# Seven staging places, routing on raw logits and later final sums in a two-layer attention and mixture-of-experts kernel

## The chip, the cores and the metric

The kernel runs on one core of one Trainium2 chip. The metric is device time in microseconds of one launch; the runs of a kernel are summed up by their median. Engine names: PE is TensorE (matmuls and transposes), DVE is VectorE, ACT is ScalarE, POOL is GpSimd, SP is SyncE, which here only issues transfers (DMAs) and waits.

## What is computed

Two layers, each a cross attention and a feed-forward block, on x of 4 x 512 rows of 512 numbers, all float32. The change is in the feed-forward block, whose reference is, shortened:

```
logits = x @ gate_weight.T                      # 2048 rows, 8 experts
scores = softmax(logits); topk_w, topk_idx = top_k(scores, 2)
y = sum over the two chosen experts e of
    topk_w * (silu(x @ gate[e].T) * (x @ up[e].T)) @ down[e].T
y = y + (silu(x @ shared_gate.T) * (x @ shared_up.T)) @ shared_down.T
```

Every expert has an inner width of 352, the shared one of 704. The block's output is added to the residual x.

## The kernel before

Each layer runs three blocks one after another: the attention's preparation, the attention, and `feed_forward`, to which the change is confined. Products are made of three matmuls each (`matmul3`: high by high, high by low, low by high), since a float32 operand is split into a high part (ACT copies and rounds it) and a low part (DVE or POOL subtract).

**The stream of steps.** The feed-forward block is one stream of 71 steps; a step takes 128 rows through one weight set: transposes of the rows (`m_xt_ps`), gate and up products (`m_gu_ps`), silu on ACT, the product on DVE (`m_hidden`), its transposes (`m_ht_ps`), and the down products (`m_y_ps`). Steps 0 to 15 (`NT` = 16) take the 16 row tiles through the first half of the shared expert and make the router's logits on the way. Steps 16 to 25 (`STEP_F` = 16, `AHEAD` = 10) take tiles 0 to 9 through the shared expert's second half. Steps 26 to 64 (`STEP_E` = 26) are 39 blocks of rows sorted by expert, each with its own weights. Steps 65 to 70 (`STEP_L` = 65) take tiles 10 to 15 through the shared expert's second half, and the tokens' final sums are made beside them.

**Order.** Every engine runs its own hand-written list, in order, and engines meet at semaphores. PE in step n: first quarter of gate and up of n+1, transposes of the hidden rows of n, row transposes of n+2, the rest of gate and up of n+1, down products of n. DVE in step n: low part of the hidden rows of n, low part of rows n+2, product of n+1, low parts of the down weights, router work, result of n. SP in step n: `load_rows(n + 3)` (once the transposes of rows n+1 are made, as there are two buffers), weight loads (`weights`), then it waits for the result of step n, stores it and loads the residual of step n+2.

**The router** (`route_shift` at line 1585 to `route_blocks` at 1638, on DVE) makes, from step 15 on, a softmax, two choices per token by maximum and code (`choose`), counts per expert by prefix sums, ranks by three matmuls on PE in step 17 (`RANK_STEP`), and from them each token's two places in the sorted list (`m_slot`).

**The scatter.** POOL waits for `m_slot` and then issues 32 indirect transfers, two a tile, that write the rows of all 16 tiles to their sorted places in `sorted_rows`. Their source is `staged`, four tiles in SBUF; tiles 0 to 3 are loaded in step 1, and later ones by SP (`load_staged`, line 1276), two before and two after the result of steps 19, 20 and 21, each after the scatter of the tile that had its place. When all are written, POOL loads the first two sorted tiles (line 1760), which PE transposes in step 24. In step 19 SP also loads the last expert's weights into the slot whose weights served the shared expert's second half.

**The end.** From step 65 on POOL gathers for each tile the two experts' rows of each token (line 1770, ten buffers, `ROWS`), in the order of `GATHERS`. DVE sums: `last_result(n)` (line 1662) for the tile of step n, with two weighted additions and one of the shared part, and `late_result(f)` (line 1672) for tiles 0 to 9, whose shared part was stored earlier (two of them in each of steps 66 to 70). The late tiles' stored parts come in by `load_late` (line 1304), eight before step 64's store and two later. The order is `last_result(n)`, then the two late tiles of step n; in step 70 the late tiles come first.

## Time and profile before

| | us |
|---|---|
| three runs, median (lowest to highest) | 1975.29 (1974.58 to 1979.39) |
| the profiled execution, its own time | 1980.19 |
| its span, first to last instruction | 1978.5 |
| PE busy | 1760.0 (89%) |
| DVE busy | 1227.7 (62%) |
| ACT busy | 864.1 (44%) |
| POOL busy | 699.2 (35%) |

The profile is one execution, recorded by the hardware: start and duration of each instruction and the semaphore that released it, landing times of transfers, and the clock granted to PE as a share of its full speed (0.949 in the mean). Busy shares are means over stages with different limits. `m_` names belong to the feed-forward block of either layer; the first one's steps lie between 372 and 890 us of the span, the second one's between 1457 and 1975.

### The profile page before, as it was taken

To read this page: it belongs to the slowest core of one execution; us is meant where nothing else is said; L and a number is where in the kernel's file an instruction comes from. 1 tells how busy PE (TensorE), PEld (TensorE's weight loads), DVE (VectorE), ACT (ScalarE), POOL (GpSimd) and SP (SyncE) were. 2 spreads that over 40 slices of the span, in tenths; PEclk is the share of its full clock that TensorE was granted. 3 is DMA by queue.
4 is the path that set the end of the run, shared out by engine and by line. 5 is a ranking of instruction groups with operands and counts; after the bars stand their busy time and mean duration, and the time that the engine had idled before them with its cause. 6 is when DMAs were issued, how large, how long until landed. Compare 5 with 4: busy or idle time off the path is not lost. (4 is left out here: it accounts for less than half of the span.)

```text
span 1978.5 us, 27774 instructions
## 1 busy us (share of the span) xinstructions
PE 1760.0 (89%) x9014; PEld 1524.5 (77%) x9014; DVE 1227.7 (62%) x1819; ACT 864.1 (44%) x1405; POOL 699.2 (35%) x491
## 2 busy tenths in 40 slices
PE   7859998799799999965968999999779969999996
PEld 5548786698689999954647888888679869999985
DVE  2269995335368989763646555555333526989866
ACT  1223331223169999711233232232122316999970
POOL 0033441100545555460016353544210054555545
PEclk9979999899989999977989999999889999999997
DMA  8965541676832232487872313220078593223248
GB/s 272 283 216 173 193 155 64 238 276 212 314 125 80 76 129 76 135 287 286 237 203 77 127 43 106 75 74 27 32 246 286 188 334 109 77 94 111 86 136 279
DMA packets 187779, 323.29 MB, mean 163 GB/s; under 512 B 16578, under 2 KB 68418, under 8 KB 185346
## 3 DMA queue, kind: packets, MB, share of 16 engines
q1 hardware_dynamic: 143170, 270.29, 40.5%
q0 software_dynamic: 10688, 34.61, 5.0%
q10 hardware_dynamic: 33792, 16.78, 2.9%
q8 instruction: 67, 1.10, 0.2%
q14 instruction: 62, 0.51, 0.1%
HBM read 201.82 MB, written 119.80 MB: 163 GB/s over the span
## 5 line engine op out<-in xcount | busy, mean ns | idle before, releaser
L1730 POOL TENSOR_TENSOR m_gu_lo<-m_w_gu,m_gu_hi 128x704 fp32r<-128x704 f32 x168 | 291.0, 1733 | 476.3 <-ACT m_gu_hi L1467 476.3
L97 PE MATMUL m_gu_ps<-m_gu_hi,m_xT 128*128 128x352 f32 (+1 forms) x1136 | 385.2, 339 | 6.7 <-POOL m_gu_lo L1730 6.7
L98 PE MATMUL m_gu_ps<-m_gu_lo,m_xT 128*128 128x352 f32 (+1 forms) x1136 | 373.4, 329 | 0.0
L99 PE MATMUL m_gu_ps<-m_gu_hi,m_xT_lo 128*128 128x352 f32 (+1 forms) x1136 | 372.8, 328 | 0.0
L1467 ACT ACTIVATE m_gu_hi<-m_w_gu 128x704 fp32r (+1 forms) x336 | 265.5, 792 | 33.0 <-PE m_gu_ps L99 20.5
L1552 DVE TENSOR_TENSOR m_gu_lo<-m_w_gu,m_gu_hi 128x704 fp32r<-128x704 f32 x168 | 228.5, 1361 | 35.1 <-ACT m_gu_hi L1467 34.9
L97 PEld LDWEIGHTS m_gu_ps<-m_gu_hi,m_xT 128*128 128x128 f32 x1136 | 219.6, 193 | 13.0 <-issue 7.4
L98 PEld LDWEIGHTS m_gu_ps<-m_gu_lo,m_xT 128*128 128x128 f32 x1136 | 219.6, 193 | 5.5
L99 PEld LDWEIGHTS m_gu_ps<-m_gu_hi,m_xT_lo 128*128 128x128 f32 x1136 | 218.8, 193 | 0.0
L97 PE MATMUL m_y_ps<-m_d_hi,m_hT 128*128 128x512 f32 x426 | 170.9, 401 | 22.5 <-DVE m_hT_lo L1570 22.5
L98 PE MATMUL m_y_ps<-m_d_lo,m_hT 128*128 128x512 f32 x426 | 169.1, 397 | 0.0
L99 PE MATMUL m_y_ps<-m_d_hi,m_hT_lo 128*128 128x512 f32 x426 | 168.9, 396 | 0.0
L1560 DVE TENSOR_TENSOR m_d_lo<-m_w_d,m_d_hi 128x512 fp32r<-128x512 f32 x252 | 158.6, 680 | 2.5 <-ACT m_d_hi L1475 2.5
L1377 PE MATMUL m_xt_ps<-all_ident,m_src 128*128 128x128 f32 x568 | 91.1, 285 | 70.0 <-DMA m_src<-xn 68.5
L1566 DVE TENSOR_TENSOR m_hidden<-m_act_gate,m_gu_ps 128x352 f32<-128x352 f32 x142 | 72.6, 512 | 123.8 <-ACT m_act_gate L1485 123.8
L1475 ACT ACTIVATE m_d_hi<-m_w_d 128x512 fp32r (+1 forms) x252 | 141.2, 622 | 12.7 <-issue 4.6
L1490 ACT ACTIVATE m_hT<-m_ht_ps 128x384 fp32r<-128x384 f32 x142 | 68.3, 481 | 169.8 <-PE m_ht_ps L1412 156.9
L1540 DVE TENSOR_TENSOR m_xT_lo<-m_xt_ps,m_xT 128x512 fp32r<-128x512 f32 x142 | 97.0, 683 | 65.8 <-ACT m_xT L1455 65.4
L1377 PEld LDWEIGHTS m_xt_ps<-all_ident,m_src 128*128 128x128 f32 x568 | 68.1, 146 | 75.9 <-DMA m_src<-xn 55.7
L1455 ACT ACTIVATE m_xT<-m_xt_ps 128x512 fp32r<-128x512 f32 x142 | 83.4, 587 | 95.9 <-PE m_xt_ps L1377 95.4
L1570 DVE TENSOR_TENSOR m_hT_lo<-m_ht_ps,m_hT 128x384 fp32r<-128x384 f32 x142 | 79.2, 557 | 70.3 <-ACT m_hT L1490 69.1
L97 PE MATMUL t_s_ps<-t_a_hi,t_x_hi 128*128 128x512 f32 x256 | 105.8, 413 | 10.6 <-DVE t_z L825 4.5
(170 smaller groups left out, 3479.8 us busy)
## 6 DMA issues: line engine op xcount, KB each, us to landing
m_w_gu<-in_gu SPq DMA_DIRECT2D x18, 1408.0 KB, 7.7
expert_rows<-m_y SPq DMA_DIRECT2D x78, 256.0 KB, 2.0
m_src<-sorted_rows SPq DMA_DIRECT2D x74, 256.0 KB, 2.7
v<-p_v_st SPq DMA_DIRECT2D x64, 256.0 KB, 4.0
a<-p_a_st ACTq DMA_DIRECT2D x64, 256.0 KB, 5.3
a_raw<-a SPq DMA_DIRECT2D x32, 512.0 KB, 6.4
v_raw<-v SPq DMA_DIRECT2D x32, 512.0 KB, 8.0
m_src<-xn SPq DMA_DIRECT2D x64, 256.0 KB, 4.7
```

The costliest lines, as they stand in the source:

```text
L97: pe.matmul(out, hi_w, hi_x, start=start, stop=False)
L98: pe.matmul(out, hi_w, lo_x, start=False, stop=False)
L99: return pe.matmul(out, lo_w, hi_x, start=False, stop=stop)
L1377: mm = pe.transpose(xt_ps[:, c, :], src[:, m % 2, c * P:(c + 1) * P], ident[:])
L1455: act.activation(xT[:, m % 2], xt_ps[:], ACT.Copy).then_inc(s_xT, 1)
L1467: act.activation(gu_hi[:, c, :, 0:F], raw_gu(expert(v), c), ACT.Copy).then_inc(s_guhi, 1)
L1475: act.activation(d_hi[:, j], raw_d(expert(v), j), ACT.Copy).then_inc(s_dhi, 1)
L1540: dve.tensor_tensor(xT_lo[:, m % 2], xt_ps[:], xT[:, m % 2].bitcast(F32), ALU.subtract).then_inc(s_xTl, 1)
L1552: dve.tensor_tensor(gu_lo[:, c, :, 0:F], raw_gu(e, c), gu_hi[:, c, :, 0:F].bitcast(F32), ALU.subtract).then_inc(s_gulo[1], 1)
L1560: dve.tensor_tensor(d_lo[:, j], raw_d(e, j), d_hi[:, j].bitcast(F32), ALU.subtract).then_inc(s_dlo, 1)
L1570: dve.tensor_tensor(hT_lo[:], ht_ps[:, 0:FC], hT[:].bitcast(F32), ALU.subtract).then_inc(s_hTl, 1)
L1730: pool.tensor_tensor(gu_lo[:, c, :, 0:F], raw_gu(e, c), gu_hi[:, c, :, 0:F].bitcast(F32), ALU.subtract).then_inc(s_gulo[0], 1)
```

## The change

Three things in `feed_forward`. First, the scatter has seven source places: the four of `staged` and three chunks of the down-weight slot of the last expert (`LENT`). Tiles 4 to 6 are loaded at the end of step 16, the others at the ends of steps 19 to 22 (`STAGE_AT`), after the residual load. The last expert's down weights follow at the end of step 23, with a POOL memset of the slot's overlap after the scatter. Second, experts are chosen on the logits themselves; the router's pieces are cut so that part stands before the product of a step and part after; the softmax weights of the two chosen experts are made in step 18, where their readiness is also what releases `s_blocks`. Third, the final sum of step n is made in DVE's step n+1, ahead of the late tiles; the late tiles' loads are spread, two at the end of each of steps 64 to 68. SP's order otherwise stays: in step n it loads rows n+3, then waits for the result of step n.

```diff
 FIRST_SLOT, SECOND_SLOT, LAST_SLOT = E - 2, E - 1, 0
 STAGED = 4
+LENT = 3
...
-GATHERS = [m for n in range(STEP_L, STEPS) for m in (
-    (*late_tiles(n), tile_at(n)) if n == STEPS - 1 else (tile_at(n), *late_tiles(n)))]
+def combined_at(n):
+
+    last = (tile_at(n),) if n == STEPS - 1 else ()
+    return (tile_at(n - 1), *late_tiles(n), *last) if n > STEP_L else ()
+
+
+STAGE_AT = {NT: (4, 5, 6), RANK_STEP + 2: (7, 8), RANK_STEP + 3: (9, 10, 11), RANK_STEP + 4: (12, 13),
+            RANK_STEP + 5: (14, 15)}
+GATHERS = [m for n in range(STEP_L, STEPS) for m in combined_at(n)]
...
+        places = [(i, staged[:, i]) for i in range(STAGED)] + [
+            (STAGED + i, w_d[:, SECOND_SLOT, i]) for i in range(LENT)]
+        PLACES = STAGED + LENT
...
+        def scattered(m):
+
+            return s_scatter[m % PLACES], 32 * (m // PLACES + 1)
...
             def load_staged(m):
-                after(sp, s_scatter[m % STAGED], 32 * (m // STAGED))
-                sp.dma_start(staged[:, m % STAGED], row_tile(xn_d, m)).then_inc(s_staged[m % STAGED], 16)
+                i, place = places[m % PLACES]
+                if m >= PLACES:
+                    sp.wait_ge(*scattered(m - PLACES))
+                elif m >= STAGED:
+                    sp.wait_ge(s_dlo, 2 * FC)
+                sp.dma_start(place, row_tile(xn_d, m)).then_inc(s_staged[i], 16)
...
                 if n == RANK_STEP + 2:
-                    sp.wait_ge(s_dlo, 2 * FC)
                     sp.wait_ge(s_blocks, 1)
-                    load_expert(SECOND_SLOT)
+                    sp.dma_start(w_gu[:, SECOND_SLOT], gu[SECOND_SLOT]).then_inc(s_experts, 16)
...
-                k = n - RANK_STEP - 2
-                if 0 <= k < NT // STAGED - 1:
-                    for m in range(STAGED * (k + 1), STAGED * (k + 1) + 2):
-                        load_staged(m)
                 weights(n)
-                if n == STEP_L - 1:
-                    for f in range(FAR):
-                        load_late(f)
...
                 if n + 2 < STEPS and not routed(n + 2):
                     load_residual(n + 2)
-                if 0 <= k < NT // STAGED - 1:
-                    for m in range(STAGED * (k + 1) + 2, STAGED * (k + 2)):
-                        load_staged(m)
+                for m in STAGE_AT.get(n, ()):
+                    load_staged(m)
+                if n == STEP_E - 3:
+                    for i in range(LENT):
+                        sp.wait_ge(*scattered(PLACES + STAGED + i))
+                    load_down(SECOND_SLOT, s_lastd, SECOND_SLOT)
                 if STEP_L <= n < STEPS - 1:
                     for f in late_tiles(n):
                         store_late(f)
-                    for f in late_tiles(n):
-                        if f + FAR < AHEAD:
-                            load_late(f + FAR)
+                k = n - STEP_L + 1
+                if k >= 0:
+                    for f in range(2 * k, min(2 * k + 2, AHEAD)):
+                        load_late(f)
...
             def choose(k, scores):
-                chain(dve.tensor_reduce(weight[:, k], scores, AX, ALU.max))
-                chain(dve.tensor_tensor(equal, scores, over_experts(weight[:, k]), ALU.is_equal))
+                chain(dve.tensor_reduce(peak[:, k], scores, AX, ALU.max))
+                chain(dve.tensor_tensor(equal, scores, over_experts(peak[:, k]), ALU.is_equal))
...
+            def route_weights():
+
+                dve.wait_ge(s_exp, 2)
+                chain(dve.tensor_reduce(denom, probs, AX, ALU.add))
+                chain(dve.reciprocal(denom, denom))
+                dve.tensor_tensor(weight[:], weight[:], denom.unsqueeze(1).to_broadcast([P, 2, NT]),
+                                  ALU.mult).then_inc(s_blocks, 1)
...
                 if n + 2 < STEPS:
                     rows_low(n + 2)
+                if n == NT - 1:
+                    route_first()
+                if n == NT:
+                    route_third()
+                if n == RANK_STEP:
+                    route_counts()
                 if n + 1 < STEPS:
                     product(n + 1)
...
-                if n == NT - 1:
-                    route_shift()
                 if v_d is not None:
                     d_low(v_d)
                 if n == NT - 1:
-                    route_scores()
+                    route_second()
...
                 if n == RANK_STEP + 1:
                     route_blocks()
+                    route_weights()
                 if n < STEP_E:
                     result(n)
-                if n == STEPS - 1:
+                if n > STEP_L:
+                    last_result(n - 1)
                     for f in late_tiles(n):
                         late_result(f)
-                if n >= STEP_L:
+                if n == STEPS - 1:
                     last_result(n)
-                if n < STEPS - 1:
-                    for f in late_tiles(n):
-                        late_result(f)
...
-            for i in range(STAGED):
-                pool.wait_ge(s_scatter[i], 32 * (NT // STAGED))
+            all_scattered(pool)
+            pool.memset(w_d[0:LAP, SECOND_SLOT, FC - 1, :], 0.0).then_inc(s_lap, 1)
```

`route_first` is the first choice, `route_second` takes the chosen logit out of the second's reach and clears two borders, `route_third` is the second choice, `route_sums` the prefix sums, `route_counts` the ranks' copy and the counts, `route_slots` the places; ScalarE makes both exponentials in step 18.

## Rows read from the trace of the kernel before

**Rows 1.** Stretches: length, busy per engine, PE clock, DMA share, GB/s.
```profile
577.10:829.60 252.50, 252.50 (x1521) 238.09 (x1520) 227.42 (x304) 237.73 (x415) 127.69 (x74) 1.00 0.28 92
477.10:563.80 86.70, 65.75 (x365) 60.62 (x364) 35.04 (x84) 19.11 (x36) 35.34 (x36) 0.90 0.68 241
836.30:889.40 53.10, 36.86 (x168) 32.01 (x167) 33.90 (x50) 6.06 (x12) 32.77 (x32) 0.80 0.81 276
497.50:553.40 55.90, 37.74 (x204) 34.90 (x203) 15.08 (x27) 7.72 (x15) 30.89 (x32) 0.86 0.91 325
```
**Rows 2.** Timeline of PE, steps 16, 17, 23: start, us, instruction, idle before.
```profile
483.32 0.50 PE L97 MATMUL m_y_ps<-m_d_hi,m_hT 128*128 128x512 f32 x1 [1.45 <-DVE m_hT_lo L1570]
488.30 0.30 PE L1402 MATMUL m_ht_ps<-m_either_r,m_earlier_r 128*128 128x128 f32 x1 [1.34 <-DVE m_before_r L1615]
...
548.91 1.12 PE L1377 MATMUL m_xt_ps<-all_ident,m_src 128*128 128x128 f32 x4 [6.60 <-DMA m_src<-xn]
```
**Rows 3.** Timeline of PE in a quiet step, 65: row transposes, first down matmul.
```profile
830.75 0.60 PE L1377 MATMUL m_xt_ps<-all_ident,m_src 128*128 128x128 f32 x4
...
834.07 0.40 PE L97 MATMUL m_y_ps<-m_d_hi,m_hT 128*128 128x512 f32 x1
```
**Rows 4.** Timeline of DVE, steps 15, 17 and 18.
```profile
475.54 0.52 DVE L1566 TENSOR_TENSOR m_hidden<-m_act_gate,m_gu_ps 128x352 f32<-128x352 f32 x1 [2.06 <-ACT m_act_gate L1485]
...
495.23 0.17 DVE L1631 TENSOR_TENSOR m_w_gu<-m_w_gu 128x8 f32<-128x8 f32 x1
...
497.06 0.18 DVE L1636 CAST m_slot<-m_w_gu 128x32 int32<-128x32 f32 x1
...
501.34 0.69 DVE L1650 TENSOR_TENSOR m_y<-m_res,m_y_ps 128x512 f32<-128x512 f32 x1
```
**Rows 5.** Timeline of POOL: first and last of 32 scatters, then sorted rows.
```profile
497.54 1.12 POOL L1753 DMA_INDIRECT sorted_rows<-m_staged,m_slot  x1 [27.39 <-DVE m_slot L1636]
...
549.48 0.96 POOL L1753 DMA_INDIRECT sorted_rows<-m_staged,m_slot  x1 [0.30 <-issue]
554.05 1.16 POOL L1760 DMA_DIRECT2D m_src<-sorted_rows  x2 [3.61 <-DMA sorted_rows<-m_staged,m_slot]
```
**Rows 6.** Instructions on m_w_d, POOL: count, ns min/median/max, first and last start.
```profile
L1747 POOL MEMSET m_w_d<- x2: 514/514/515, 366.7 to 1451.5; 32x512 f32 x2
```
**Rows 7.** DMA issues in the front: count, KB each, us from issue to landing.
```profile
m_w_gu<-in_gu SPq DMA_DIRECT2D x1, 1408.0 KB, 9.7
...
m_src<-xn SPq DMA_DIRECT2D x1, 256.0 KB, 5.8
...
m_src<-sorted_rows POOLq DMA_DIRECT2D x2, 256.0 KB, 3.1
```
**Rows 8.** Timeline of PE, steps 66 and 68.
```profile
845.38 0.80 PE L97 MATMUL m_y_ps<-m_d_hi,m_hT 128*128 128x512 f32 x1 [3.86 <-DVE m_hT_lo L1570]
...
863.65 1.12 PE L1377 MATMUL m_xt_ps<-all_ident,m_src 128*128 128x128 f32 x4 [5.15 <-DMA m_src<-xn]
...
869.28 0.40 PE L97 MATMUL m_y_ps<-m_d_hi,m_hT 128*128 128x512 f32 x1
```
**Rows 9.** Timeline of DVE in the end: first sum, product of step 69, last sum.
```profile
842.57 0.78 DVE L1656 SCALAR_TENSOR_TENSOR m_w_d<-m_w_gu,m_weight,m_res 128x512 f32<-128x512 f32 x1 [7.28 <-DMA m_w_gu<-expert_rows,m_slot]
...
869.98 0.52 DVE L1566 TENSOR_TENSOR m_hidden<-m_act_gate,m_gu_ps 128x352 f32<-128x352 f32 x1 [3.86 <-ACT m_act_gate L1485]
...
888.69 0.69 DVE L1670 TENSOR_TENSOR m_y<-m_w_d,m_y_ps 128x512 f32<-128x512 f32 x1
```
**Rows 10.** Timeline of SP's issues in the end.
```profile
844.89 0.34 SPq L1339 DMA_DIRECT2D x<-m_y  x1
...
855.20 1.25 SPq L1259 DMA_DIRECT2D m_src<-xn  x1
```
**Rows 11.** DMA issues in the end, loads of rows 69 and 70 alone.
```profile
m_src<-xn SPq DMA_DIRECT2D x1, 256.0 KB, 5.6
...
m_src<-xn SPq DMA_DIRECT2D x1, 256.0 KB, 8.4
```

More of the change, by code:

```diff
@@ L1116, in feed_forward @@
         rest = temporary(E)
-        ends = [temporary(E) for _ in range(3)]
+        ends = [temporary(GL + E) for _ in range(4)]
         slot_f = temporary(2, NT)
@@ L1139, in feed_forward @@
         s_store = [sem(f"store{i}") for i in range(2)]
-        s_staged = [sem(f"staged{i}") for i in range(STAGED)]
-        s_scatter = [sem(f"scatter{i}") for i in range(STAGED)]
+        s_staged = [sem(f"staged{i}") for i in range(STAGED + LENT)]
+        s_scatter = [sem(f"scatter{i}") for i in range(STAGED + LENT)]
+        s_lastd = sem("lastd")
         s_rawgu = [sem(f"rawgu{c}") for c in range(KC)]
@@ L1212, in rows_loaded, with all_scattered @@
             return s_src[n % 2], 16 * (n // 2 + (1 if n < STEP_E else 0))
+        def scattered(m):
+            return s_scatter[m % PLACES], 32 * (m // PLACES + 1)
+        def all_scattered(eng):
+            for m in range(NT - PLACES, NT):
+                eng.wait_ge(*scattered(m))
         class Expert:
@@ L1241, in weights_loaded @@
             elif v == 2 and what == 0:
-                eng.wait_ge(s_experts, 48 * E)
+                eng.wait_ge(s_experts, 48 * (E - 1) + 16)
+            elif v == 2 and what == "d":
+                eng.wait_ge(s_lap, 3)
+                eng.wait_ge(s_lastd, 32)
             elif v == LAST_V and what == 0:
@@ L1638, in route_blocks @@
             def route_blocks():
-                chain(dve.tensor_tensor(past[0:1], ends[2][0:1, :].unsqueeze(1).to_broadcast([1, MAX_BLOCKS, E]),
+                chain(dve.tensor_tensor(past[0:1], ends[3][0:1, GL:].unsqueeze(1).to_broadcast([1, MAX_BLOCKS, E]),
                                         block_start[:].unsqueeze(2).to_broadcast([1, MAX_BLOCKS, E]), ALU.is_le))
@@ L1750, in _ @@
             for m in range(NT):
-                pool.wait_ge(s_staged[m % STAGED], 16 * (m // STAGED + 1))
+                i, place = places[m % PLACES]
+                pool.wait_ge(s_staged[i], 16 * (m // PLACES + 1))
                 for k in range(2):
                     pool.indirect_dma_start(out=sorted_d, out_offset=bass.IndirectOffsetOnAxis(
-                        ap=slot[:, k, m:m + 1], axis=0), in_=staged[:, m % STAGED], in_offset=None).then_inc(
-                            s_scatter[m % STAGED], 16)
-            for i in range(STAGED):
-                pool.wait_ge(s_scatter[i], 32 * (NT // STAGED))
+                        ap=slot[:, k, m:m + 1], axis=0), in_=place, in_offset=None).then_inc(
+                            s_scatter[i], 16)
+            all_scattered(pool)
+            pool.memset(w_d[0:LAP, SECOND_SLOT, FC - 1, :], 0.0).then_inc(s_lap, 1)
             for n in range(STEP_E, STEP_E + 2):
```

60 lines of the change are left out of this document (32 added, 28 removed).

## The prediction

> **What bounds the kernel now.** I read the table of stretches first [rows 1], cut where a step's last down-projection matmul ends. The 38 steps 27 to 64 take 252.5 us, 6.645 us each, with TensorE busy from end to end: nothing in the change touches what sets that pace. Two other stretches of each feed-forward block are longer than their matmuls. From the end of step 15 to the end of step 24 (I call it the front) nine steps take 86.7 us where nine quiet ones take 59.8: 26.9 us too many. From the end of step 65 to the last sum (the end) 53.1 us pass, at a mean granted clock of 0.80. The second layer repeats the first within 0.5 us in both, so everything below is worked out for the first layer and doubled.
>
> Then the waits. In the front TensorE stands before the transposes of rows that have not landed, 6.60 us the longest shown, and twice for a long VectorE chain, 1.45 and 1.34 us [rows 2]. In the end it stands 3.86 us for a VectorE held by the gathered rows and 5.15 us for rows 70 [rows 8]. After a long wait it also runs slower: from the transposes to the first down matmul a quiet step takes 3.3 us [rows 3], the step after the 5.15 us wait 5.6 us [rows 8], 2.3 us more.
>
> Three places of a quiet step are needed below, counted from its start, the end of the step before, 829.6 us here [rows 3]: its transposes begin at 1.15 us, its gate and up products end at 4.5, and VectorE's product, which follows them by 1.2 us, ends at 5.7.
>
> **The front, part by part.** Time is counted from the end of step 15, 477.1 us. The scatter's first issue is at 20.4, its last ends at 73.3 (550.44 us); its 32 issues are 1.26 us apart (0.96 and 0.30), 40.4 us in all, and so GpSimd stood idle 12.5 us in between; the first sorted rows are asked for 3.6 us after the last issue and land 3.1 us later, at 80.0 [rows 5, 7].
>
> *Routing moved to the raw logits.* VectorE has 2.06 us idle before its product in a step [rows 4]. The first choice, five operations at 0.32 us, is 1.6 us and fits. The third piece, 1.9 us, starts 0.8 us later and pushes its product back by 0.8; the product has some 2 us before TensorE wants it. So the two VectorE waits go: step 16 returns 1.45 us and about 0.5 of slow restart, step 17 1.34; the rank matmuls stay, 0.6 us. Without that cover each piece would cost its own 1.6 to 1.9 us. Moving the exponentials off step 15 also lets the down weights' split start at once. Of the slot chain, 2.0 us still follow the product [rows 4]; steps 16 and 17 end at 6.65 and 13.9, the product ends 1.0 us before that, so the slots are there at 14.9 and the scatter starts at 15.2: 5.2 us earlier.
>
> *Weights made later.* Step 18's VectorE chain gets two more tensor operations, a wait for ScalarE's two exponentials and three more: about 2 us by the 0.3 us of such operations. Queued behind is that step's result, at 501.34 now, 0.4 us after the step [rows 4]; SyncE waits for it before it asks for rows 22. That load, 5.8 us in a crowd [rows 7], comes 1 to 2 us late in step 20. It costs nothing in the end, because the sorted rows are later still; it would cost its 1 to 2 us if they weren't.
>
> *Seven places.* Tiles 4 to 6 are there at the start, so 14 issues run without a wait, until 32.9. Tiles 7 and 8 are asked for after the result of step 19 (28.5), and in the queue stand behind the last expert's gate and up weights, asked for at 25.1 and 9.7 us under way [rows 7]: 34.8, then a store, a residual and the tile at 0.8 to 0.9 us each (0.26 MB at the 325 GB/s of the front [rows 1] are 0.8), 37.4. GpSimd is idle 4.5 us. Tiles 12 to 15 follow a step's end at a time and cost about 3 us more. So the last issue ends at 15.2 + 40.4 + 7.5 = 63.1. Then 3.6 us, the new memset of 0.5 [rows 6] and 3.1: sorted rows at 70.3, where a step without a wait would have wanted them near 60. TensorE stands some 10 us there, restarts slowly (5.6), and ends step 24 2.2 us after that: 78.1 instead of 86.7, a gain of **8.6 us**. Bounds: if nothing held GpSimd but the order in which tiles are asked for, tiles 14 and 15 leave SyncE at 49, land 5.8 later, scatter 5.1, and with the same 7.2 the rows are there at 67 less the 1 or so by which an uncrowded load is quicker: gain 13. If the transfers set the time, see the first rival: 6.
>
> The last expert's down weights, moved to the end of step 23, stand behind waits for tiles 11 to 13 and before no load of rows that is wanted soon; they are read two steps later, so I cost them at nothing, or 2 us on the last scatters if they crowd them.
>
> The Trainium skill (DMA: Bandwidth & Descriptors, Issuing engines are not separate DMA queues) speaks against this part: all queues run on the same 16 engines, so more places buy only issue time. Its Specifications put one core's share of HBM at about 358 GB/s; by that, an estimate, the front would gain 10 to 11 us. The trace moved 325 GB/s there with the engines 0.91 busy [rows 1], which agrees.
>
> **The end, part by part.** Time is counted from the end of step 65, 836.3 us.
>
> *What goes.* Step 66 no longer waits for the first gathered rows, so it takes 6.65 us instead of 13.3. The eight late residual loads no longer stand before the last expert store; the gathers start about 4 us earlier, which the path below doesn't need.
>
> *What comes.* The sum of step n now stands in VectorE's step n+1, behind the product of step n+2. SyncE waits for that sum before it stores it, and only then starts its next step, whose first act is the load of rows n+4. That load used to be asked for about a step earlier. In numbers: in step 66 the product ends at 5.7; the sum of step 65 takes 2.3 us (842.57 to the store at 844.89 [rows 9, 10]) and is there at 8.0. SyncE issues store, residual, two late loads and then rows 69, at 0.4 to 0.5 us each: 9.9. Such a load took 5.6 us with two ahead of it and 8.4 with six [rows 11]; with four I take 7.0, so the rows are there at 16.9. TensorE wants them at 6.65 + 1.15 = 7.8 and stands 9 us. It restarts slowly: products end at 16.9 + 5.6 = 22.5, VectorE's at 23.7, the sum of step 66 at 26.0. Now SyncE has store, residual, two late stores, two late loads, and rows 70 as seventh, issued at 28.7. The nearest row is 8.4, with the same seven spread over 4.8 us; here they come within 2.7, so I take 9.3 (5.6 to 10.7): rows 70 at 38.0. Now TensorE takes them at 27.35 (863.65 us [rows 8]). That is 10.7 us later.
>
> From there to the last sum now: VectorE's product of step 69 ends 6.8 us after those transposes begin (870.5), and 18.9 us later the last sum ends (889.38) [rows 9]. The first stays; the second gets one more sum, 2.3, and loses a wait of 0.6: 20.6. So the end is at 38.0 + 6.8 + 20.6 = 65.4 instead of 53.1: a loss of **12.3 us**. Bounds: with rows 69 at 5.6 and rows 70 at 5.6 us 15.5 and 33: loss 7.5; with 8.4 and 10.7 it is 15.
>
> **Sum.** 12.3 - 8.6 = 3.7 us a layer, 7.4 in both. The profiled execution took 1980.19 us; it would become 1987.6. The median of the runs shown lies 4.9 us below it, so I forecast 1983 us, slower by 0.4%. A measurement of this kernel tells a change of about 0.3%, 5.9 us, from none.
>
> **Rivals.**
> 1. *The front is bound by the transfers themselves.* 55.9 us at 325 GB/s are 18.2 MB [rows 1]; three tiles of 0.26 MB are now loaded before. 17.4 MB at the same rate take 53.5 us from 15.2, and with 4.2 us more the rows are there at 73: gain 6, sum +12.6, 1988 us. For it: 0.91 busy. Against it: 12.5 us of GpSimd idle, which are a matter of order. Chance 0.2; it is inside my range. The Trainium skill's rule of the 16 shared engines, named above, is this rival's mechanism.
> 2. *The crowd is thinner* (the other side). With the eight late loads spread out and three tiles early, transfers in line follow each other at 0.8 us, not at the twice that which the gathers beside them leave. Then GpSimd is never starved, gain 13, and rows 69 and 70 land 5.6 us after issue, loss 7.5: -11 us in both layers, 1964 us. It decides from where a load of rows in the end takes under 6 us and sorted rows land before 67. Against it: the gathers keep their pace until about 39, through both loads. Chance 0.15.
> 3. *The two cancel.* Transfers half as crowded as I take them: gain 10.5 in the front, loss 10 in the end, within 5 us in both layers, 1975 us. For it: the sizes of gain and loss are close and each is uncertain by some 3 us. Chance 0.29.
>
> My forecast holds 0.36. Slower is 0.36 + 0.2 = 0.56, same 0.29, faster 0.15. The bounds of the parts, 6 to 13 and 7.5 to 15, together give -11 to +18 us; I take 1965 to 1995.
>
> **What would show it.** Right: the first scatter issue near 15 us after step 15 and no VectorE wait in steps 16 and 17; a wait of about 10 us for the first sorted rows where there is none now; step 66 without a wait, then two waits of 8 us or more for rows 69 and 70, each load issued within 3 us after a final sum. Wrong: loads of rows 69 and 70 that land before TensorE asks, or a last sum earlier than 53 us after step 65; sorted rows before 67 or after 73 us; a longer quiet step.

## The result, and the profile after

| | us |
|---|---|
| before, in the same session, median of 4 runs | 1977.34 (1974.58 to 1982.99) |
| after, median of 4 runs | 2002.92 (1994.54 to 2008.79) |
| ratio, 95% interval | 1.0122 (1.0079 to 1.0166) |
| forecast, range | 1983 (1965 to 1995) |

The change made the kernel slower by 1.2%, 25.6 us by the medians. The sign was forecast; the time lies above the range.

The profiled execution after took 1994.54 us, the fastest of the four; a second profiled one (experiment 1) took 2003.59. Both are read here. First the stretches after, cut as in [rows 1] (length, busy per engine, PE clock, DMA share, GB/s): 38 quiet steps, the front and the end of the first layer, then those of the second.

```profile
571.89:824.43 252.54, 252.54 (x1522) 238.28 (x1521) 227.75 (x304) 237.61 (x415) 128.38 (x75) 1.00 0.28 90
474.96:558.56 83.60, 65.72 (x366) 61.34 (x365) 33.08 (x83) 20.22 (x36) 35.90 (x37) 0.88 0.71 251
831.07:894.85 63.78, 35.50 (x169) 31.79 (x167) 34.22 (x50) 6.05 (x12) 30.04 (x30) 0.77 0.75 250
1565.52:1650.03 84.51, 66.94 (x365) 62.42 (x364) 33.09 (x83) 20.27 (x36) 35.95 (x37) 0.88 0.71 247
1922.55:1988.89 66.34, 34.58 (x168) 30.58 (x167) 34.24 (x50) 6.05 (x12) 30.00 (x30) 0.79 0.73 241
```

The quiet steps are as they were. The front went from 86.7 and 86.4 us to 83.6 and 84.5, a gain of 3.1 and 1.9 where 8.6 a layer was forecast. The end went from 53.1 in both layers to 63.8 and 66.3, a loss of 10.7 and 13.2 where 12.3 was forecast. The same four stretches in the second profiled execution:

```profile
474.65:558.96 84.31, 65.90 (x365) 61.16 (x364) 33.20 (x83) 20.12 (x36) 35.87 (x37) 0.88 0.71 248
831.48:899.30 67.82, 35.22 (x169) 31.21 (x167) 34.22 (x50) 6.05 (x12) 30.60 (x30) 0.75 0.70 235
1574.90:1657.62 82.72, 66.17 (x366) 61.71 (x365) 33.07 (x83) 20.21 (x36) 35.95 (x37) 0.90 0.70 252
1930.15:1997.91 67.76, 36.10 (x168) 32.11 (x167) 34.22 (x50) 6.04 (x12) 30.64 (x30) 0.73 0.70 235
```

Its fronts gain 2.4 and 3.7 us, its ends lose 14.7 twice: 29.4 - 6.1 = 23.3 us, and its own time lies 23.4 above that of the profiled execution before (2003.59 - 1980.19). So here the two stretches account for all of it, and that is partly luck: what lies outside them, ahead of the end of step 15, is 2.4 us shorter than before in the first layer and 2.4 longer in the second. In the first profile it is shorter in both, by 2.1 and 2.5 us, so that the 23.9 - 5.0 = 18.9 us of the two stretches show as 14.35 in its own time (1994.54 - 1980.19).

Where TensorE stands now: its timeline in steps 16, 21, 24, 67 and 68 of the first layer (start, us, instruction, idle before and what ended it), which answers to [rows 2, 8].

```profile
476.40 0.66 PE L1402 MATMUL m_xt_ps<-all_ident,m_src 128*128 128x128 f32 x4 [0.15 <-DMA m_src<-xn]
...
515.14 1.12 PE L1402 MATMUL m_xt_ps<-all_ident,m_src 128*128 128x128 f32 x4 [4.96 <-DMA m_src<-xn]
...
551.03 1.11 PE L1402 MATMUL m_xt_ps<-all_ident,m_src 128*128 128x128 f32 x4 [12.38 <-DMA m_src<-sorted_rows]
...
848.05 1.12 PE L1402 MATMUL m_xt_ps<-all_ident,m_src 128*128 128x128 f32 x4 [9.04 <-DMA m_src<-xn]
...
866.96 1.12 PE L1402 MATMUL m_xt_ps<-all_ident,m_src 128*128 128x128 f32 x4 [10.13 <-DMA m_src<-xn]
```

The two VectorE waits of steps 16 and 17 are gone. The wait for the first sorted rows is there, 12.38 us. So are the waits for rows 69 and 70, 9.04 and 10.13. Not foreseen is 4.96 us in step 21, for rows 23.

GpSimd between the scatters (the first, those behind a wait, the last, and the memset), which answers to [rows 5]:

```profile
490.24 1.12 POOL L1794 DMA_INDIRECT sorted_rows<-m_staged,m_slot  x1 [22.18 <-DVE m_slot L1662]
...
513.93 0.95 POOL L1794 DMA_INDIRECT sorted_rows<-m_staged,m_slot  x1 [6.10 <-DMA m_staged<-xn]
...
530.08 0.96 POOL L1794 DMA_INDIRECT sorted_rows<-m_w_d,m_slot  x1 [3.82 <-DMA m_w_d<-xn]
...
537.98 0.96 POOL L1794 DMA_INDIRECT sorted_rows<-m_staged,m_slot  x1 [3.15 <-DMA m_staged<-xn]
...
541.78 0.96 POOL L1794 DMA_INDIRECT sorted_rows<-m_staged,m_slot  x1 [0.30 <-issue]
547.56 0.51 POOL L1798 MEMSET m_w_d<- 32x512 f32 x1 [4.83 <-DMA sorted_rows<-m_staged,m_slot]
```

The scatter starts 15.3 us after step 15, as forecast. Then GpSimd waits before tile 7 (6.10), tile 12 (3.82) and tile 14 (3.15). The 0.30 that every issue has taken off each, this is 12.2 us of idle time: as much as the 12.5 before, where 7.5 was forecast. From the last issue's end to the last landing 4.8 us pass, 3.6 before. This last figure varies most: in the second layer it is 5.3 after and 2.7 before, in the second profile 6.0 and 2.9.

SyncE's issues, in the front and then in the end (as [rows 10]):

```profile
499.51 0.44 SPq L1324 DMA_DIRECT2D m_w_gu<-in_gu  x1
...
503.95 1.24 SPq L1307 DMA_DIRECT2D m_staged<-xn  x2
505.24 0.52 SPq L1284 DMA_DIRECT2D m_src<-xn  x1
...
525.24 0.95 SPq L1307 DMA_DIRECT2D m_w_d<-xn  x2
...
531.77 1.26 SPq L1307 DMA_DIRECT2D m_staged<-xn  x2
...
840.86 0.46 SPq L1284 DMA_DIRECT2D m_src<-xn  x1
...
859.85 0.54 SPq L1284 DMA_DIRECT2D m_src<-xn  x1
```

The issues of 499 and 505 us by size and time to landing (KB each, us), as in [rows 7]:

```profile
m_w_gu<-in_gu SPq DMA_DIRECT2D x1, 1408.0 KB, 8.8
...
m_staged<-xn SPq DMA_DIRECT2D x1, 256.0 KB, 9.8
m_src<-xn SPq DMA_DIRECT2D x1, 256.0 KB, 9.9
```

One chain is to be seen in these. The weights are asked for at 499.51, tiles 7 and 8 and rows 23 behind them; rows 23 take 9.9 us, TensorE waits for them in step 21, so that step's result is late, and only behind that result does SyncE ask for tiles 12 and 13 (525.24), and behind the next one for 14 and 15 (531.77). By these issue times the 4.96 us that TensorE lost on rows are handed on to GpSimd, whose waits before tiles 12 and 14 are 3.82 and 3.15; experiment 5 puts this reading to a test.

### The profile page after: what moved, and what is told of

Its sections match the earlier page's. It is cut to its first block and busy times, and to the rows that moved or that the text cites. A ratio compares the mean times of both kernels' runs of the same rounds, so it can differ in the third digit from the quotient of the medians.

```text
span 1992.8 us, 27930 instructions
## 1 busy us (share of the span) xinstructions
PE 1754.1 (88%) x9014; PEld 1523.8 (76%) x9014; DVE 1226.9 (62%) x1819; ACT 865.1 (43%) x1407; POOL 698.3 (35%) x493
## 5 line engine op out<-in xcount | busy, mean ns | idle before, releaser
L1578 DVE TENSOR_TENSOR m_gu_lo<-m_w_gu,m_gu_hi 128x704 fp32r<-128x704 f32 x168 | 227.6, 1355 | 60.0 <-ACT m_gu_hi L1492 59.6
```

The source lines that it names most:

```text
L1578: dve.tensor_tensor(gu_lo[:, c, :, 0:F], raw_gu(e, c), gu_hi[:, c, :, 0:F].bitcast(F32), ALU.subtract).then_inc(s_gulo[1], 1)
```

## The experiments

Fifteen experiments were run, each against runs of the kernel before on the same chip; the ratio is to those. The front and the end are from each one's profiled execution, first and second layer; before has 86.7, 86.4 and 53.1, 53.1.

| | what it is | median us | ratio (95%) | front | end |
|---|---|---|---|---|---|
| 1 | after, again | 2004.68 | 1.0133 (1.0112 to 1.0155) | 84.3, 82.7 | 67.8, 67.8 |
| 2 | before + later sums | 2006.73 | 1.014 (1.0118 to 1.0162) | 85.7, 85.4 | 64.3, 68.0 |
| 3 | before + front's parts | 1978.08 | 0.9995 (0.9977 to 1.0013) | 84.5, 85.4 | 53.7, 52.9 |
| 4 | after + rows ahead | 1971.59 | 0.9955 (0.994 to 0.9971) | 83.1, 84.6 | 50.3, 50.7 |
| 5 | 3 + weights later | 1969.23 | 0.9959 (0.9943 to 0.9974) | 80.3, 79.8 | 51.6, 52.5 |
| 6 | 3 with four places | 1975.05 | 0.9988 (0.9971 to 1.0004) | 80.9, 87.0 | 52.1, 51.9 |
| 7 | 4 + late loads in step 63 | 1967.86 | 0.9938 (0.9921 to 0.9955) | 83.2, 86.2 | 48.3, 47.0 |
| 8 | 7 + weights later | 1956.62 | 0.9884 (0.9865 to 0.9903) | 82.5, 80.6 | 49.0, 47.9 |
| 9 | before + weights at 22 | 1978.94 | 0.9997 (0.998 to 1.0014) | 87.4, 85.9 | 52.8, 51.9 |
| 10 | before + rows ahead | 1971.88 | 0.996 (0.9945 to 0.9974) | 85.8, 84.9 | 50.7, 50.6 |
| 11 | 8 + tiles a step earlier | 1953.92 | 0.9871 (0.985 to 0.9891) | 78.7, 78.0 | 48.1, 46.8 |
| 12 | 10 + late loads in step 63 | 1965.76 | 0.9928 (0.9905 to 0.9951) | 86.0, 86.3 | 46.6, 46.4 |
| 13 | before + weights at 21 | 1983.03 | 1.0018 (1.0007 to 1.0028) | 90.3, 88.3 | 52.5, 53.1 |
| 14 | 11 + down weights last | 1955.87 | 0.9881 (0.9852 to 0.9909) | 76.2, 81.0 | 47.7, 47.3 |
| 15 | 11 with the old sums | 1954.37 | 0.9881 (0.9861 to 0.9902) | 78.9, 78.1 | 46.3, 46.8 |

**1. The changed kernel again**, unchanged.

> The changed kernel once more, for a second trace and a narrower interval. Theory: the loss stands in the end of each block (63.8 and 66.3 us in the first trace against 53.1 before), where the loads of rows 69 and 70 are asked for behind a final sum, and the front returns only 2 to 3 us a layer. Then the time is 14 to 26 us above before, and a trace of a slower execution has its extra microseconds in the end or in the front, not in the quiet steps, which stay at 6.645 us. Rival: the extra time of the slower executions is outside the changed stretches (attention, preparation); then both ends stay within 1 us of 63.8 and 66.3.

Measured 1.0133, so the result repeats; its stretches are shown above. Its profiled execution took 9.1 us more than the first: the ends took 5.5 more, the fronts 1.1 less, and 4.7 lie outside both. So theory and rival each have about half of the spread.

**2. The later sums alone**, on the kernel before, with the order of gathers and the spread late loads that belong to them.

```diff
+                if n > STEP_L:
+                    last_result(n - 1)
                     for f in late_tiles(n):
                         late_result(f)
...
-                if n == STEP_L - 1:
-                    for f in range(FAR):
-                        load_late(f)
...
+                k = n - STEP_L + 1
+                if k >= 0:
+                    for f in range(2 * k, min(2 * k + 2, AHEAD)):
+                        load_late(f)
```

> Only the third part of the change: final sums a step later, late loads spread; router and staging as before. Theory: the end grows by 10 to 13 us a layer, front unchanged at 86.5, time +20 to +26 us. Rival, that the loss comes from the front's part or from both together: the end alone costs less than 10 us in both layers.

Measured 1.014, with ends of 64.3 and 68.0 us: this part alone costs as much as the whole change.

**3. The front's parts alone**: the changed kernel with the edit of experiment 2 undone.

> Only the first two parts: seven places and the router on logits; the end as before. Theory: the front takes 82 to 85 us instead of 86.5, the end 53, time 4 to 8 us below before. Rival 1 (front bound by its transfers, gain 6 a layer): -12 us. Rival 2, that the front is no shorter on most executions: within 3 us of before.

Measured 0.9995 (0.9977 to 1.0013): no gain that shows. In its trace the fronts are 2.2 and 1.0 us shorter than before. This is the step of the prediction that failed, and the experiments on the front below are about it.

**4. Rows 69 and 70 asked for ahead of the wait for a sum.** The changed kernel with

```diff
-                if n + 3 < STEPS and n + 3 not in (STEP_E, STEP_E + 1):
+                if n + 3 < STEPS and n + 3 not in (STEP_E, STEP_E + 1) and n <= STEP_L:
                     load_rows(n + 3)
+                if STEP_L <= n < STEPS - 4:
+                    load_rows(n + 4)
```

> The changed kernel with the loads of rows 69 and 70 asked for in steps 65 and 66 before SyncE waits for the final sum, nothing else. Theory: the two waits of 9 to 12 us go, steps 66 to 68 take near 6.65 us, and the end is then bound by VectorE's sums and the gathers at 44 to 48 us, 6 or more below before; time 15 to 25 us below before. Rival, that a row load is slow there because the gathers crowd the transfers, wherever it is asked for: TensorE still waits 4 us or more for rows 69 and 70 and the end stays above 53 us.

Measured 0.9955: of the change's 1.3% loss all is gone, and 0.45% more. So the loss was these loads' place behind SyncE's wait. The gain is smaller than expected, with ends of 50.3 and 50.7 us. The end, all of it and 11.6 us of its later part:

```profile
834.92:885.21 50.29, 33.28 (x169) 29.01 (x167) 34.30 (x50) 6.06 (x12) 31.86 (x30) 0.82 0.89 314
867.50:879.10 11.60, 4.49 (x12) 2.87 (x10) 5.95 (x9) 0.49 (x1) 6.30 (x7) 0.63 1.02 395
```

The transfers now fill it: 0.89 of the 16 engines in the mean, where the changed kernel had 0.75, and 395 GB/s at the close. In step 70 TensorE waits 7.11 us for VectorE:

```profile
874.92 0.79 PE L97 MATMUL m_y_ps<-m_d_hi,m_hT 128*128 128x512 f32 x1 [7.11 <-DVE m_hT_lo L1598]
```

**5. The last expert's gate and up weights later**, on experiment 3:

```diff
                 if n == RANK_STEP + 2:
-                    sp.wait_ge(s_blocks, 1)
-                    sp.dma_start(w_gu[:, SECOND_SLOT], gu[SECOND_SLOT]).then_inc(s_experts, 16)
...
                 for m in STAGE_AT.get(n, ()):
                     load_staged(m)
+                if n == RANK_STEP + 5:
+                    sp.wait_ge(s_blocks, 1)
+                    sp.dma_start(w_gu[:, SECOND_SLOT], gu[SECOND_SLOT]).then_inc(s_experts, 16)
```

> The parts on the front alone (the end as in the kernel before, 1978 us), with one load moved: the last expert's gate and up weights (8.8 us under way in the trace after) are asked for at the end of step 22, behind tiles 14 and 15, and no longer in step 19 ahead of tiles 7 and 8 and of rows 23. Theory (the order of the requests took the gain): step 21's wait of 4 to 6 us for rows 23 goes, GpSimd's idle time between the scatters falls from 13 us to about 7, the first sorted rows land near 70 us after the end of step 15 in place of 76 to 78, and the stretch from step 15 to step 24 takes 78 to 80 us in place of 84.5 to 85.4: 5 to 6 us a layer, about 1967 us. Rival (the transfers set the time, whatever their order): the weights now compete with the last scatters and the sorted rows, the wait moves from rows 23 to the sorted rows or to the split of these weights, the stretch stays within 1.5 us of 85, and the time is 1975 to 1982 us.

Measured 0.9959, and fronts of 80.3 and 79.8 us: some 4 to 5.5 us a layer less than in experiment 3 by one load's place, as the first theory said. GpSimd in experiment 3, before tile 7 and before the memset, and then here, before tiles 7, 9, 12 and 14 and before the memset:

```profile
520.08 0.96 POOL L1799 DMA_INDIRECT sorted_rows<-m_staged,m_slot  x1 [6.78 <-DMA m_staged<-xn]
...
553.44 0.51 POOL L1803 MEMSET m_w_d<- 32x512 f32 x1 [6.35 <-DMA sorted_rows<-m_staged,m_slot]
```
```profile
512.00 0.96 POOL L1798 DMA_INDIRECT sorted_rows<-m_staged,m_slot  x1 [2.51 <-DMA m_staged<-xn]
517.93 0.96 POOL L1798 DMA_INDIRECT sorted_rows<-m_staged,m_slot  x1 [1.18 <-DMA m_staged<-xn]
530.08 0.96 POOL L1798 DMA_INDIRECT sorted_rows<-m_w_d,m_slot  x1 [4.86 <-DMA m_w_d<-xn]
535.43 0.96 POOL L1798 DMA_INDIRECT sorted_rows<-m_staged,m_slot  x1 [0.60 <-DMA m_staged<-xn]
545.75 0.51 POOL L1802 MEMSET m_w_d<- 32x512 f32 x1 [5.56 <-DMA sorted_rows<-m_staged,m_slot]
```

The wait before tile 7 fell from 6.78 to 2.51, and all of GpSimd's idle time between the scatters from 11.1 to 8.0 us (second layer: 12.5 to 8.4). TensorE's wait for rows 23 fell from 4.77 to 2.49 (6.19 to 1.40). With it the requests behind a step's result moved: counted from the end of step 15, tiles 14 and 15 are asked for at 53.4 instead of 56.0, and the last issue ends at 63.7 instead of 66.4. That is the chain described above. From last issue to last landing 5.6 and 4.8 us pass, 6.4 in both layers of experiment 3, so the weights beside the last scatters did not lengthen that here. The sorted rows are taken at 72.8 and 72.1, not near 70 as expected.

**6. Four places instead of seven**, on experiment 3 (`LENT = 0`, tiles 4 to 6 asked for at the end of step 18).

> The parts on the front alone, with four places for the staged tiles in place of seven: tiles 4 to 6 are asked for at the end of step 18 in place of step 16, the other requests where the change puts them. Theory (what arrives late for GpSimd are the tiles from 7 on, in a crowd that the early scatters themselves make): the early places move idle time only, GpSimd stands in front of tile 4 instead of tile 7, and the stretch from step 15 to step 24 grows by 0 to 2 us a layer: 1976 to 1984 us. Rival (the three places save their issue time): the stretch grows by 4 us or more a layer, 1986 us or more.

Measured 0.9988 (0.9971 to 1.0004), not slower than with seven. The three places bring nothing that shows: where GpSimd in experiment 3 idles 6.5 us before tile 7, here it idles 2.9 before tile 4 and 5.3 before tile 7 (first layer). The two fronts differ by 6 us between the layers (80.9 and 87.0), so a trace of one layer is not enough here.

**7. The late residual loads in step 63**, on experiment 4:

```diff
+                if n == STEP_L - 2:
+                    for f in range(FAR):
+                        load_late(f)
...
-                k = n - STEP_L + 1
-                if k >= 0:
-                    for f in range(2 * k, min(2 * k + 2, AHEAD)):
+                if n == STEP_L + 3:
+                    for f in range(FAR, AHEAD):
                         load_late(f)
```

> The changed kernel with rows 69 and 70 asked for ahead (1971.6 us), and with the first eight late residual loads asked for together in step 63, where TensorE waits for nothing, in place of two a step in the end. Theory (the end, 50.3 us at 315 GB/s, is now full of transfers): 8 x 0.26 MB are 2.1 MB less there, at 380 GB/s 5.5 us, so the end takes about 45 us in place of 50.5 and the time is 1960 to 1964 us. Rival (VectorE's 34 us of sums and the chain of the last three steps set the end): 0 to 2 us a layer, 1968 to 1972 us.

Measured 0.9938, ends 48.3 and 47.0: 2 to 3.7 us a layer, between the two theories, since 45 was not reached.

**8. Experiments 5 and 7 together.**

> The changed kernel with all three moves: rows 69 and 70 ahead, the late residual loads in step 63, the last expert's gate and up weights at the end of step 22. If the moves are independent, each gives what it gives alone: by the theories of the two other runs some 1950 us; by their rivals 1968 to 1972 us. A sum that falls short of the parts by more than 5 us would show that one move's gain is taken by the other's transfers, which is not expected, because the two stretches lie 270 us apart.

Measured 0.9884. The moves add up: 0.9938 and another 0.0036 from the front (0.9995 to 0.9959) would be 0.9902, inside the interval.

**9. The weights later, without the change**: on the kernel before, the last expert's gate, up and down weights asked for at the end of step 22 in place of step 19.

> The kernel before with one load moved and nothing else of the change: the last expert's weights (gate, up and down) are asked for at the end of step 22 in place of step 19. Theory (the order of that load is what the front was waiting for, and the earlier scatter and the three places bring little): step 21's wait of 7 us shrinks to 2 to 4, the first sorted rows land near 75 us after the end of step 15 in place of 80, the stretch from step 15 to step 24 takes 81 to 83 us in place of 86.5, and the time is 1967 to 1972 us, no more than 4 us behind the parts on the front with the same move (1969.2 us). Rival (the change's early scatter is what lets the move pay): under 2 us a layer, 1975 to 1979 us.

Measured 0.9997 (0.998 to 1.0014): the theory, that the order alone was what held the front, is wrong as far as this load goes. The close of the scatter there:

```profile
546.08 0.96 POOL L1752 DMA_INDIRECT sorted_rows<-m_staged,m_slot  x1 [0.30 <-issue]
554.80 1.16 POOL L1759 DMA_DIRECT2D m_src<-sorted_rows  x2 [7.76 <-DMA sorted_rows<-m_staged,m_slot]
```

GpSimd ends its last issue 68.4 us after step 15, five earlier than before, and then the scatters need 7.76 us to land in place of 3.61 [rows 5]: the weights, asked for at 543.3, are in the same transfers' way. The second layer has 7.83; with the weights in step 19 the old front has 2.6 to 3.6 in all eight layers of four kernels (before and experiments 2, 10 and 12). Sorted rows at 79.9, as before.

**10. Rows 69 and 70 ahead, without the change**: the edit of experiment 4 on the kernel before.

> The kernel before with rows 69 and 70 asked for one step earlier, ahead of SyncE's wait for the final sum, and the sums where they were. Theory (the later sums are needed for the gain, because with the old order VectorE stands for the gathered rows with a product queued behind it): the 5 us wait for rows 70 goes, a wait of about 4 us for VectorE stays in step 66 and a part of the rest comes back in steps 68 to 70, the end takes 49 to 51 us in place of 53, and the time is 1972 to 1976 us. Rival (the whole loss and gain of the end is the rows' place in SyncE's queue): the end takes 47 to 48.5 us as in the run with the late loads in step 63, and the time is 1966 to 1969 us.

Measured 0.996, the same as experiment 4 (0.9955). The wait for VectorE in step 66 stays, as the theory said, and yet the end is no longer:

```profile
845.13 0.80 PE L97 MATMUL m_y_ps<-m_d_hi,m_hT 128*128 128x512 f32 x1 [3.66 <-DVE m_hT_lo L1572]
```

**11. The staged tiles a step earlier**, on experiment 8:

```diff
-STAGE_AT = {NT: (4, 5, 6), RANK_STEP + 2: (7, 8), RANK_STEP + 3: (9, 10, 11), RANK_STEP + 4: (12, 13),
-            RANK_STEP + 5: (14, 15)}
+STAGE_AT = {NT: (4, 5, 6), RANK_STEP + 2: (7, 8, 9), RANK_STEP + 3: (10, 11, 12, 13), RANK_STEP + 4: (14, 15)}
```

> The version with all three moves (1956.6 us), and the staged tiles asked for a step earlier: 7 to 9 at the end of step 19, 10 to 13 of step 20, 14 and 15 of step 21. Theory (what still holds GpSimd is the end of a step that its requests ride on): its idle time between the scatters falls from about 8 us to 3 to 5, the first sorted rows land near 69 us after step 15 in place of 72 to 74, the stretch takes 77 to 79 us in place of 80.6 to 82.5, and the time is 1949 to 1953 us. Rival (the transfers set the time now): the scatters land later instead, the stretch stays within 1 us, 1955 to 1959 us.

Measured 0.9871 (0.985 to 0.9891), 1953.9 us, the fastest median of the study, with fronts of 78.7 and 78.0 us. The step from experiment 8 is inside the intervals; the trace says which way. GpSimd's idle time is 5.5 and 1.5 us, but the last landing comes 6.3 and 8.1 us after the last issue (6.5 and 5.4 in experiment 8, with 8.9 and 7.7 idle): part of what GpSimd idles less, it waits at the close.

**12. The old sums with the loads moved**: experiment 10, and the eight late loads in step 63 in place of 64.

> The kernel before with rows 69 and 70 asked for a step earlier (1971.9 us alone) and the eight late residual loads in step 63 in place of 64; the final sums stay where they were, so that it differs from the changed kernel with the same two moves (1967.9 us) by the front and the place of the sums alone. Theory (the later sums pay once the rows are there: step 66 loses its wait of 3.7 us for VectorE): here that wait stays at 2 to 4 us, the end takes 49 to 50.5 us in place of 47 to 48, and the time is 1968 to 1972 us. Rival (the sums' place is worth nothing, the end is bound by the gathers): the gathers start some 4 us earlier than in the kernel before, the wait goes, the end takes 46 to 48 us, and the time is 1962 to 1967 us.

Measured 0.9928 against experiment 7's 0.9938, ends 46.6 and 46.4. The rival was right: the place of the sums is worth nothing that shows. The wait of step 66 for VectorE fell to 0.22 and 1.68 us, as the gathers start earlier.

**13. The weights at the end of step 21**, otherwise as experiment 9.

> The kernel before with the last expert's weights (gate, up, down) asked for at the end of step 21: one step earlier than in the run that moved them to the end of step 22 and gained nothing (1978.9 us), and two later than before. Theory (there the load met the last scatters: 7.1 us from the last issue's end to the last landing where the kernel before has 2.9): asked for before the last four tiles are scattered it is through by then, the first sorted rows land near 76 us after the end of step 15 in place of 80, the stretch from step 15 to step 24 takes 82 to 84 us, and the time is 1970 to 1975 us. Rival (with the old front every place of this load costs what it saves, so that the move pays only with the early scatter): within 1.5 us of 86.5, 1976 to 1982 us.

Measured 1.0018 (1.0007 to 1.0028), fronts of 90.3 and 88.3: worse, so the theory falls here too. SyncE's issues, and TensorE in step 23:

```profile
539.52 0.39 SPq L1273 DMA_DIRECT2D m_w_gu<-in_gu  x1
539.95 0.46 SPq L1269 DMA_DIRECT2D m_w_d<-in_dn  x1
...
541.04 0.48 SPq L1259 DMA_DIRECT2D m_src<-xn  x1
```
```profile
553.12 0.69 PE L1376 MATMUL m_xt_ps<-all_ident,m_src 128*128 128x128 f32 x2 [11.06 <-DMA m_src<-xn]
```

Rows 25 stand behind the weights, take 12.0 us, and TensorE waits 11.06 for them. The sorted rows land at 78.1, 1.9 us sooner than before, and no longer matter.

**14. The last expert's down weights after all scatters**, on experiment 11 (`all_scattered(sp)` in place of the wait for three places).

> The version with all moves and earlier tiles (1953.9 us), with the last expert's down weights asked for only when all scatters have landed, not beside the last of them. Theory (these 0.7 MB hold up the last scatters): the last landing comes 1 to 3 us sooner after the last issue, the stretch from step 15 to step 24 takes 76 to 77.5 us in place of 78 to 78.7, and the time is 1950 to 1952 us. Rival (the gate and up weights in front of them are what the scatters stand behind, or the sorted rows now stand behind the down weights): no change, 1952 to 1957 us.

Measured 0.9881 (0.9852 to 0.9909), fronts of 76.2 and 81.0: no change that shows. From last issue to last landing 6.7 and 8.3 us pass, 6.3 and 8.1 in experiment 11, so the rival was right: the down weights are not what the last scatters stand behind.

**15. The best front with the old sums**: experiment 11 with the order of sums of the kernel before.

> The version with all moves and earlier tiles (1953.9 us), with the final sums back where the kernel before makes them. If the place of the sums is worth nothing, as the pair of runs without the front's moves says (1967.9 us with, 1965.8 without), the end takes 46 to 47.5 us and the time is 1950 to 1955 us; if the later sums matter once the front is short, 1956 us or more.

Measured 0.9881 (0.9861 to 0.9902) against 0.9871, ends 46.3 and 46.8 against 48.1 and 46.8. Again the later sums bring nothing.

## Why the prediction went wrong, point by point

**Right: what TensorE and VectorE do.** The first scatter issue at 15.3 (15.2 forecast), no VectorE wait in steps 16 and 17, step 66 without a wait, the quiet step unchanged.

**Right: the end, its mechanism and nearly its size.** In the first profile rows 69 are asked for at 9.8 us after step 65 (9.9) and taken at 17.0 (16.9), rows 70 asked for at 28.8 (28.7) and taken at 35.9 (38.0), and 27.9 us follow to the last sum (27.4). Experiment 2 has the whole loss, experiment 4 takes it away with the rows' place alone. In the second profile the ends are 67.8:

```profile
841.25 0.46 SPq L1284 DMA_DIRECT2D m_src<-xn  x1
...
863.43 0.48 SPq L1284 DMA_DIRECT2D m_src<-xn  x1
```
```profile
850.37 0.90 PE L1402 MATMUL m_xt_ps<-all_ident,m_src 128*128 128x128 f32 x3 [10.95 <-DMA m_src<-xn]
...
872.66 0.69 PE L1402 MATMUL m_xt_ps<-all_ident,m_src 128*128 128x128 f32 x2 [13.12 <-DMA m_src<-xn]
```

Rows 69 and 70 are under way for 9.1 and 9.2 us there, and rows 70 are asked for 3.2 us later than forecast, since rows 69 came late. The bound for rows 69 was 8.4, from a row with six ahead; it was too low. The six ends of the change's two profiles and of experiment 2 lose 10.7 to 14.9 us, 13.2 in the mean, where 12.3 was taken and 15 was the bound.

**Wrong: the front's gain of 8.6 us.** The step that failed is "the last issue ends at 15.2 + 40.4 + 7.5 = 63.1", and behind it the sorted rows at 70.3. Measured: 67.8 and 76.0 (77.4 in the second profile); rows after 73 us were one of the forecast's own signs of being wrong. Term by term in the first layer: before tile 7 GpSimd stood 5.8 us instead of 4.5; before tiles 12 to 15 6.4 instead of 3; from the last issue to the landing 4.8 instead of 3.6. Together 5.9 us, of which 5.5 show in the front's length (83.6 instead of 78.1). Of the forecast's error against the second profile (23.4 - 7.4 = 16.0 us), the two fronts make 17.2 - 6.1 = 11.1, the two ends 29.4 - 24.6 = 4.8.

Two assumptions of the forecast stand behind that. The first: a late load of rows (22, in step 20) "costs nothing in the end, because the sorted rows are later still"; rows 23, right behind the weights, it didn't look at. The trace of the kernel before had that wait, the longest of its front, and it is not among the rows read:

```profile
524.33 1.11 PE L1377 MATMUL m_xt_ps<-all_ident,m_src 128*128 128x128 f32 x4 [7.82 <-DMA m_src<-xn]
```

The sentence is wrong because SyncE asks for the next tiles only behind a step's result: TensorE's wait in step 21 is handed on to tiles 12 to 15. Experiment 5 removes more than half of what was missing by moving one load, and experiment 11, which lets the tiles' requests ride on earlier steps, comes to 78.7 and 78.0 us, what the forecast had for the change itself.

The second: that the order of requests alone sets the time, and the transfers only if rival 1 holds (chance 0.2). The stretch from the first scatter to the first sorted rows, one row each from the traces of the kernel before, the changed one (and again, up to its last landing), experiments 5 and 9, and both layers of 11:

```profile
497.54:557.10 59.56, 41.40 (x218) 38.18 (x218) 15.56 (x28) 8.19 (x16) 32.05 (x34) 0.86 0.88 314
```
```profile
490.24:551.00 60.76, 43.07 (x241) 40.08 (x238) 17.54 (x35) 13.26 (x24) 34.06 (x36) 0.87 0.85 303
490.24:547.54 57.30, 43.07 (x241) 40.08 (x238) 17.54 (x35) 13.26 (x24) 30.89 (x32) 0.89 0.88 313
```
```profile
491.89:549.30 57.41, 42.04 (x242) 39.05 (x241) 17.56 (x35) 13.34 (x24) 34.18 (x36) 0.92 0.90 321
```
```profile
499.20:558.60 59.40, 42.72 (x227) 39.20 (x225) 16.74 (x30) 9.34 (x18) 32.78 (x35) 0.86 0.93 324
```
```profile
491.42:548.10 56.68, 45.32 (x241) 41.83 (x240) 17.57 (x35) 13.45 (x24) 34.28 (x36) 0.91 0.89 311
1565.11:1619.20 54.09, 41.91 (x242) 38.93 (x239) 17.56 (x35) 13.28 (x24) 34.30 (x36) 0.94 0.95 341
```

Two things can be read there. The order of requests moves the stretch though its start stays (15.0 to 16.6 us after step 15): the six fronts of the change's two profiles and of experiment 3 take 60.3 to 62.7 us, those of experiment 5 57.4 and 57.0, those of experiment 11 56.7 and 54.1. But GpSimd's idle time is not gained whole: experiment 9 has 7.6 us of it where the kernel before has 12.5, and its stretch is as long (59.4 and 59.6), because its last scatters need 4.2 us more to land. So the change moved the start by 5 us and gained nothing in length: its idle time stayed at 12.2, and its last scatters landed 2.9 to 6.0 us after their issue, before 2.7 and 3.6.

Rival 1 was nearest to the front's gain (6 a layer, measured 1.9 to 3.7), but its mechanism, a fixed rate of 325 GB/s, is not what these rows show. The changed kernel, experiment 5 and the second layer of 11 moved the same 18.4 MB (length times GB/s) at 303, 321 and 341 GB/s, so no one rate sets the time (the first layer of 11 moved 17.6 MB at 311). Its numbers were too good as well: it took 17.4 MB in 53.5 us; up to the last landing the changed kernel moved 57.30 us x 313 GB/s = 17.9 MB. Of the 5.2 us of earlier start 4.0 were left at the sorted rows, and 3.1 at the end of step 24.

This may also be why the weights' move pays with the early scatter (experiment 5) and not without (9 and 13). In experiment 5 the load is asked for 9 us ahead of the last issue's end, in 9 only 4 us, into the last scatters, and in 13 ahead of rows 25. That it is the earlier start itself is a reading of these traces and not shown; a kernel with the routing change and the old four places and old refill order was not tried.

**The parts, settled.** Later sums, with the order of gathers and the spread loads that came with them: all of the loss as made, and worth nothing that shows when the rows are asked for ahead (experiments 12 and 15). Seven places: nothing that shows (experiment 6). Routing on logits: starts the scatter 5 us earlier; with the loads as the change orders them that gains nothing that shows (0.9995), with one load moved it comes to 0.9959. The softmax weights made later: rows 22, forecast to be 1 to 2 us late in step 20, hold TensorE there for 2.2 us in the second profile and for 2.6 and 2.5 in experiment 6, and for less than 0.6 in the first profile; what this costs the front was not separated. What stays open is why the same front differs by up to 6 us between the two layers of one execution (experiments 6 and 14). In experiment 6 most of it, 4.6 us, lies between the last issue and the last landing (1.9 and 6.5 us).

## What to carry to other kernels

Where one engine's hand-written list both waits for results and asks for loads, moving a result later moves every load behind it: list the loads behind the wait and ask for them ahead of it, before judging the move itself. A late transfer that only makes an engine wait is not free if later requests ride on that engine's results, even when a later wait would seem to cover it. And less idle time of the engine that issues transfers is no gain by itself: experiment 9 has 5 us less of it than the kernel before, and its last scatters need 4 us more to land. See what else is under way at the close before you count it.

## What was not expected of the hardware

A load of 256 KB of rows took 4.2 us when asked for 0.5 us ahead of the 1408 KB of weights, 9.9 behind them and two tiles, and 12.0 in experiment 13 behind gate, up and down weights. The Trainium skill (DMA: Bandwidth & Descriptors, Queues, rings and completion order) says that a DMA engine consumes the descriptors of one queue in order; the landings of experiment 13 agree: gate and up weights at 548.5, the two parts of the down weights at 551.4 and 552.5, and the rows, asked for last, at 553.0.

The rate of 325 GB/s, read in the front before and taken for the transfers' pace, is no ceiling: 393 and 395 GB/s are reached, at a DMA share of 1.01 and 1.02, in a stretch of 10 us of the changed kernel's front (505.20 to 515.20, below) and in the later part of experiment 4's end. The Trainium skill (Perfetto Trace Analysis, Engine Utilization) allows one core more than the 358 GB/s share that the forecast named, up to some 435 when it is alone; the trace agrees with that.

```profile
505.20:515.20 10.00, 5.04 (x30) 4.43 (x28) 1.90 (x4) 0.95 (x2) 2.99 (x5) 0.95 1.01 393
```
